# Segment sums of message passes as fp32 products with one-hots widened on GpSimd, and one root for two norms

## The diff under test

The segment sum takes the fp32 message as it is and the one-hots widened from bf16 to fp32: 8 fp32 products a step in place of 24 bf16 products, with no split of the message. GpSimd copies the one-hots of each group to fp32 (`hot_wide`, two copies a step) in place of its two subtractions, and each copy follows one of the two gathers. The sums of the first norm of one step and of the second norm of the step four before it lie side by side (`sizes`), so that one root and one reciprocal serve both. The buffer of one-hots comes free after the widening and not after the product. The blocks of VectorE, ScalarE and TensorE stand in another order.

```diff
-            rest = lb("rest", [P, 2 * GT, D], F32, 2)
-            piece2 = lb("piece2", [P, 2 * GT, D], BF16, 2)
-            stat = lb("stat", [P, 6, 2 * GT], F32, WA)
+            hot_wide = lb("hot_wide", [P, 2 * GT, P], F32, 2)
+            sizes = lb("sizes", [P, 3, 2, 2 * GT], F32, WA)
...
-            def top(x_):
-                return x_[:].bitcast(BF16)[:, :, 1:2 * D:2]
+            def norms(part):
+
+                if p := part(4):
+                    return p[0], p[2], p[2] - WA
+                if p := part(8):
+                    return p[0], p[2] + WA, p[2]
 
...
-                            at_least(sp, s["acc_ps"], n - WB8)
+                            at_least(sp, s["hot_wide"], 2 * (n - WB8))
...
-                    def tick(part):
-                        if p := part(9):
-                            h, st, n, nth = p
-                            pool.wait_ge(s["rest"], n)
-                            at_least(pool, s["acc_ps"], n - 2)
-                            pool.tensor_tensor(piece2[h % 2][:], rest[h % 2][:], top(rest[h % 2]),
-                                               ALU.subtract).then_inc(s["piece2"], 1)
+                    def gather(h, g):
+                        pool.indirect_dma_start(
+                            out=far_in[h % WA][:, g * GT:(g + 1) * GT, :].rearrange("p j f -> p (j f)"),
+                            out_offset=None, in_=spread_f, in_offset=bass.IndirectOffsetOnAxis(
+                                ap=gather_ids[h // WA][:, 2 * (h % WA) + g:2 * (h % WA) + g + 1], axis=0),
+                        ).then_inc(far_ready[h % WA], 16)
+
+                    def widen(h, g):
+                        pool.tensor_copy(hot_wide[h % 2][:, GT * g:GT * (g + 1), :],
+                                         hot[h][:, GT * g:GT * (g + 1), :]).then_inc(s["hot_wide"], 1)
+
+                    def tick(part):
                         if p := part(0):
                             h, st, n, nth = p
                             if h % WA == 0:
                                 pool.wait_ge(s["ids"], 2 * nth - (h < WA))
                             at_least(pool, s["z"], n - WA)
+                            pool.sem_inc(turn, 1)
+                            gather(h, 0)
+                        if p := part(8):
+                            h, st, n, nth = p
+                            if first:
+                                pool.wait_ge(s["hot"], n)
+                            else:
+                                pool.wait_ge(hot_in[h], 16 * nth)
+                            at_least(pool, s["acc_ps"], n - 2)
+                            pool.sem_inc(turn, 1)
+                            widen(h, 0)
+                        if p := part(0):
+                            h, st, n, nth = p
                             if h % WA == WA - 1 and not (isinstance(st, int) and st + 1 >= steps):
                                 take_ids(1 - h // WA, st + 1)
                             pool.sem_inc(turn, 1)
-                            for g in range(2):
-                                pool.indirect_dma_start(
-                                    out=far_in[h % WA][:, g * GT:(g + 1) * GT, :].rearrange("p j f -> p (j f)"),
-                                    out_offset=None, in_=spread_f, in_offset=bass.IndirectOffsetOnAxis(
-                                        ap=gather_ids[h // WA][:, 2 * (h % WA) + g:2 * (h % WA) + g + 1], axis=0),
-                                ).then_inc(far_ready[h % WA], 16)
+                            gather(h, 1)
                         if p := part(8):
-                            h, st, n, nth = p
-                            pool.wait_ge(s["message"], n)
-                            at_least(pool, s["acc_ps"], n - 2)
-                            pool.tensor_tensor(rest[h % 2][:], m[h % WA][:], top(m[h % WA]),
-                                               ALU.subtract).then_inc(s["rest"], 1)
+                            widen(p[0], 1)
 
                     if first:
                         pool.wait_ge(ids_in, 16)
                     take_ids(0, 0)
-                    rolling(pool, steps, WB8, 9, tick)
+                    rolling(pool, steps, WB8, 8, tick)
 
                 @block.vector
                 def _(dve):
-                    def tick(part):
-                        if p := part(5):
-                            h, st, n, nth = p
-                            dve.wait_ge(s["root1"], n)
-                            dve.reciprocal(stat[h % WA][:, 2, :], stat[h % WA][:, 1, :]).then_inc(s["rec1"], 1)
+                    for k in range(WA):
+                        dve.memset(sizes[k][:, 0, 1, :], 1.0).then_inc(s["sized"], 1)
+                    dve.wait_ge(s["sized"], WA)
+
+                    def tick(part):
+                        if p := part(8):
+                            h, st, n, nth = p
+                            dve.wait_ge(s["square2"], n)
+                            dve.tensor_reduce(sizes[h % WA][:, 0, 1, :], vv[:], AX, ALU.add).then_inc(s["sum2"], 1)
+                        if p := part(4):
+                            h, st, n, nth = p
+                            dve.wait_ge(s["square1"], n)
+                            dve.tensor_reduce(sizes[h % WA][:, 0, 0, :], zz[:], AX, ALU.add).then_inc(s["sum1"], 1)
+                        if first and (p := part(2)):
+                            h, st, n, nth = p
+                            dve.wait_ge(rec_in[h], 16 * nth)
+                            at_least(dve, s["hot"], n - 1)
+                            keys_in_window(dve, key_in, rec[h][:, :, :, DST_F:DST_F + 1].broadcast_to([P, 2, GT, 4]),
+                                           0, 2 * st, 2).then_inc(s["key"], 1)
+                            dve.wait_ge(s["key"], n)
+                            at_least(dve, s["hot_wide"], 2 * (n - WB8))
+                            at_least(dve, kept[h], 16 * (nth - 1))
+                            one_hots(dve, hot[h], key_in, 2 * GT).then_inc(s["hot"], 1)
+                        if p := part(3):
+                            h, st, n, nth = p
+                            dve.wait_ge(s["near"], n)
+                            dve.wait_ge(far_ready[h % WA], 32 * (2 * nth - (h < WA)))
+                            at_least(dve, s["relu_turned"], n - WA)
+                            dve.tensor_tensor(flat(z[h % WA]), BH[:], flat(far_in[h % WA]), ALU.add).then_inc(s["z"], 1)
                         if p := part(10):
                             h, st, n, nth = p
                             w = window_ids(mybir.EngineType.DVE, 0, 2 * st, 2)
...
                                 mark = s["acc_added" if g else "acc_first"]
                                 dve.tensor_tensor(row, row, BA[h % 2][:, g * D:(g + 1) * D], ALU.add).then_inc(mark, 1)
                                 dve.wait_ge(mark, n)
-                        if p := part(4):
-                            h, st, n, nth = p
-                            dve.wait_ge(s["square1"], n)
-                            dve.tensor_reduce(stat[h % WA][:, 0, :], zz[:], AX, ALU.add).then_inc(s["sum1"], 1)
+                        if p := norms(part):
+                            h, k, n = p
+                            dve.wait_ge(s["root"], k)
+                            dve.reciprocal(sizes[h % WA][:, 2, :, :], sizes[h % WA][:, 1, :, :]).then_inc(s["rec"], 1)
                         if p := part(8):
                             h, st, n, nth = p
-                            dve.wait_ge(s["square2"], n)
-                            dve.tensor_reduce(stat[h % WA][:, 3, :], vv[:], AX, ALU.add).then_inc(s["sum2"], 1)
-                        if first and (p := part(2)):
-                            h, st, n, nth = p
-                            dve.wait_ge(rec_in[h], 16 * nth)
-                            at_least(dve, s["hot"], n - 1)
-                            keys_in_window(dve, key_in, rec[h][:, :, :, DST_F:DST_F + 1].broadcast_to([P, 2, GT, 4]),
-                                           0, 2 * st, 2).then_inc(s["key"], 1)
-                            dve.wait_ge(s["key"], n)
-                            at_least(dve, s["acc_ps"], n - WB8)
-                            at_least(dve, kept[h], 16 * (nth - 1))
-                            one_hots(dve, hot[h], key_in, 2 * GT).then_inc(s["hot"], 1)
-                        if p := part(3):
-                            h, st, n, nth = p
-                            dve.wait_ge(s["near"], n)
-                            dve.wait_ge(far_ready[h % WA], 32 * (2 * nth - (h < WA)))
-                            at_least(dve, s["relu_turned"], n - WA)
-                            dve.tensor_tensor(flat(z[h % WA]), BH[:], flat(far_in[h % WA]), ALU.add).then_inc(s["z"], 1)
-                        if p := part(8):
-                            h, st, n, nth = p
-                            dve.wait_ge(s["root2"], n)
```

(98 more changed lines are left out.)

## The computation

```python
def _ln(x):
    m = jnp.mean(x, axis=-1, keepdims=True)
    v = jnp.mean(jnp.square(x - m), axis=-1, keepdims=True)
    return (x - m) * jax.lax.rsqrt(v + EPS)

def _ffn(x, w, b):
    return jax.nn.relu(_ln(x @ w + b))
...
for l in range(N_LAYERS):          # 3
    m = jnp.concatenate([x[dst], x[src], edge_features], axis=-1)   # 64 + 64 + 16
    m = _ffn(m, msg_w1[l], msg_b1[l])
    m = _ffn(m, msg_w2[l], msg_b2[l])
    agg = jax.ops.segment_sum(m, dst, num_segments=N_NODES)
    h = jnp.concatenate([x, agg], axis=-1)
    x = x + _ffn(h, upd_w[l], upd_b[l])
```

## Where the time went without the edit

| what | value |
|---|---|
| median of three runs | 10775.0 us (10772.78 to 10775.26) |
| profiled execution | 10773.35 us, span 10771.7 us |
| mean granted TensorE clock | 0.803 of full speed |
| TensorE busy | 7445.1 us (69% of the span) |
| TensorE weight loads busy | 6338.0 us (59%) |
| VectorE busy | 6626.6 us (62%) |
| ScalarE busy | 5801.4 us (54%) |
| GpSimd busy | 7512.4 us (70%) |

### One profiled run, no edit

How to read it: one execution, slowest core, us unless ns; L and a number is a source line. 1 busy time by engine, 2 the same in 40 slices (tenths; PEclk the granted TensorE clock), 3 DMA queues, 4 the chain that set the end, 5 groups by cost and what they waited for, 6 DMA issues and landing times. The chain is left out here.

```text
span 10771.7 us, 370369 instructions
## 1 busy us (share of the span) xinstructions
PE 7445.1 (69%) x126133; PEld 6338.0 (59%) x126134; DVE 6626.6 (62%) x16043; ACT 5801.4 (54%) x15784; POOL 7512.4 (70%) x9327
## 2 busy tenths in 40 slices
PE   6666666645587777787777877776778856445666
PEld 5444444434476666676666866666766646445566
DVE  7444444455538888447775367774389983654686
ACT  2555555545529999448886288883278952001000
POOL 2777777777647888558886488881079965774786
PEclk8555555555599999899998999997999989668767
DMA  6222222279996666585554955557999959667887
GB/s 241 70 66 70 66 70 66 66 249 320 258 360 207 203 203 202 191 301 170 170 169 112 366 176 171 170 150 215 402 291 274 275 176 346 195 194 249 293 257 201
DMA packets 1309923, 2215.99 MB, mean 206 GB/s; under 512 B 301035, under 2 KB 756988, under 8 KB 1282814
## 3 DMA queue, kind: packets, MB, share of 16 engines
q1 hardware_dynamic: 979550, 1174.10, 34.5%
q0 software_dynamic: 217824, 515.78, 16.9%
q10 hardware_dynamic: 112320, 523.03, 12.1%
HBM read 1321.38 MB, written 845.82 MB: 201 GB/s over the span
## 5 line engine op out<-in xcount | busy, mean ns | idle before, releaser
L638 POOL DMA_INDIRECT by_src<-sort_rec,slots x1560 | 1540.0, 987 | 651.2 <-issue 650.9
L1311 POOL DMA_INDIRECT NEAR<-spread_f,gather_ids_l x1368 | 1321.3, 966 | 338.7 <-issue 253.7
L1386 ACT ACTIVATE z_l<-z_l,stat_l 128x64 f32<-128x64 f32 x5472 | 1438.2, 336 | 0.0
L772 PE MATMUL bank<-hots_t 104*128 104x512 bf16 (+3 forms) x1568 | 612.2, 466 | 721.5 <-ACT junk L597 721.4
L1474 PE MATMUL bank<-m_l,NEAR 128*128 128x64 bf16 x5472 | 557.1, 193 | 514.2 <-issue 391.0
L1474 PEld LDWEIGHTS bank<-m_l,NEAR 128*128 128x128 bf16 x5472 | 491.7, 97 | 558.5 <-issue 549.6
L772 PEld LDWEIGHTS bank<-hots_t 104*128 104x128 bf16 x1568 | 217.4, 139 | 1020.4 <-ACT junk L597 833.4
L1320 POOL TENSOR_TENSOR rest_l<-m_l 128x512 f32<-128x512 f32 x684 | 716.0, 1047 | 136.7 <-DVE m_l L1374 128.0
L1486 PE MATMUL bank<-wm_diag,zr_t_l 128*128 128x128 f32 x5472 | 806.8, 291 | 0.0
L1486 PEld LDWEIGHTS bank<-wm_diag,zr_t_l 128*128 128x128 f32 x5472 | 674.3, 194 | 156.3 <-issue 156.3
L1300 POOL TENSOR_TENSOR piece_l<-rest_l 128x512 bf16<-128x512 f32 x684 | 710.9, 1039 | 59.9 <-POOL rest_l L1320 12.2
(11 more groups left out here) (384 smaller groups left out, 26633.7 us busy)
## 6 DMA issues: line engine op xcount, KB each, us to landing
spread_f<-unit_rows_a ACTq DMA_DIRECT2D x342, 512.0 KB, 5.9
hot_t_l<-dst_hots_t SPq DMA_DIRECT2D x456, 256.0 KB
NEAR<-dst_hots SPq DMA_DIRECT2D x456, 256.0 KB, 3.1
unit_hot_a<-src_hots_t SPq DMA_DIRECT2D x342, 256.0 KB, 4.1
dst_hots<-NEAR SPq DMA_DIRECT2D x228, 256.0 KB, 2.4
dst_hots_t<-hot_t_l SPq DMA_DIRECT2D x228, 256.0 KB, 2.1
NEAR<-dst_hots_t SPq DMA_DIRECT2D x114, 512.0 KB, 12.2
spread_f<-sum_unit_rows ACTq DMA_DIRECT2D x114, 512.0 KB, 6.0
```

Source lines behind the costliest of these rows:

```text
L638: pool.indirect_dma_start(out=by_src, out_offset=bass.IndirectOffsetOnAxis(ap=slots[h][:, j:j + 1], axis=0), in_=rec[h][:, j, :], in_offse ...
L772: pe.matmul(to, lhsT=cols[:, t * P:width], rhs=cols[:, 0:width], start=True, stop=False, skip_group_check=True)
L1311: pool.indirect_dma_start(out=far_in[h % WA][:, g * GT:(g + 1) * GT, :].rearrange("p j f -> p (j f)"), out_offset=None, in_=spread_f, in_o ...
L1386: last = act.activation(z[h % WA][:, t, :], z[h % WA][:, t, :], ACT.Relu, scale=stat[h % WA][:, 2, t:t + 1])
```

## A guess before measuring

TensorE was to replace GpSimd as the bound; 0.2 us less in 456 steps and 0.1 in 228 gave 91 + 23 = 114 us less. Expected 10660 us, between 10575 and 10790, with chance 0.73 of faster.

## Timing with the edit

New time over old: 1.0694, so slower.

The changed kernel takes 11517.71 us (median of 8 runs, 11500.74 to 11570.67) against 10774.7 us before (8 runs, 10770.81 to 10790.11). The ratio is 1.0694, with a 95% interval of 1.0678 to 1.0711: it is 6.9% slower.

A forecast was written before the change was run, and what follows sets the result against it.

The forecast's parts named there:

- The price of the fp32 segment sums: TensorE, each step: eight fp32 products as 16 instructions take 1.83 us, against 0.81 us for 24 bf16 products.
- GpSimd stopping to be the bound: GpSimd, each step: busy time falls from 4.02 us to 3.2 us with two copies in place of two subtractions.
- widening copy: GpSimd: one one-input copy of 512 elements takes 0.6 to 0.7 us, against some 1.04 us for a subtraction.
- TensorE as the new bound at 4.4 to 4.5 us a step: Passes two and three: TensorE's busy time rises by about 1.0 us to some 4.45 us and sets the step.
- 0.3 us of holes a step: Strongest opposing case: TensorE idles between groups, passes take 4.75 and 5.2 us a step, kernel about 10880 us; slower 0.17.
- Pass one was forecast at 4.9 us a step: Pass one: step falls from about 5.0 to 4.9 us, TensorE going from 3.87 to 4.9, ScalarE to 4.6.
- The joined root: ScalarE, each step: one small root fewer, put at 0.2 us.

## Afterwards

### Why the prediction was wrong

- **Main cause.** The changed kernel is 6.9% slower because its block order closes a ring of waits between TensorE and VectorE. TensorE's second product moved to the start of its tick, where it waits for a message that VectorE makes last in its own tick; VectorE's `z` of that tick waits for the `near` product, which TensorE now does behind the second product; and VectorE's additions into ACC moved between `z` and the message. Moving the additions back ahead of `z` alone brought 11517.7 us down to 10805.1 us; giving the kernel before those two moves alone took it from 10779.5 to 11757.1 us.
- **The price of the fp32 segment sums was nearly right.** The forecast put 16 instructions at 1.83 us; they were busy 1.99 us a step, and 1.92 us from their start to the next group's in the kernel with the additions moved back. Their weight loads are longer too: a median of 192 ns for an fp32 load against 97 ns for a bf16 one. How much of the price is due to the loads no run separates. The Trainium skill ("TensorE: Matmul & The Clock Gate", "Weight-path perf modes") says that the fast weight load is on for 128 weights only where the input is not fp32; the two medians agree with that.
- **GpSimd stopping to be the bound was right.** The forecast was 0.6 to 0.7 us for a widening copy; it took 0.657 us, against about 1.04 us for a subtraction of the same size with two inputs. The Trainium skill ("GPSIMD Engine Reference", "Engine selection") says that two-input operations are the slow ones there and that one-input ones run roughly at line rate; the two durations agree in their order. GpSimd's busy time fell by 543.6 us, and none of it reached the end.
- **TensorE as the new bound at 4.4 to 4.5 us a step was right as a capacity and wrong as a forecast.** With the additions moved back, and so the ring open, the step of pass two was 4.36 us in the timeline and 1003.0/227 = 4.42 us on average. In the changed kernel it was 1366.8/227 = 6.0 us in pass two and 5.9 in pass three. The step that failed is the one from busy time to step time. The forecast added up each engine's work and took the largest sum, TensorE's, as the step, and allowed 0.3 us of holes a step as its worst case. No term of it comes from the new order of the blocks and the waits around them. The holes before the bias product alone were 0.70 us a step, and a step at full clock took 5.16 to 5.5 us.
- **The clock was taken as full without a word, and it fell.** The granted clock was 0.84 to 0.88 in passes two and three of the changed kernel, against 0.98 to 0.99 before: TensorE spent part of the time at 1.2 GHz, where eight fp32 products of 128 columns took up to 2.08 us in place of 1.16 us. These products, the transposes and the `near` products lie in the ring, so the lower clock lengthens the step at once: in 160 us of the timeline of pass two, steps with a stretch at the low level took 6.65 to 7.1 us, those without 5.16 to 5.5 us, against 4.6 us before. So the loss of 322.5/227 = 1.4 us a step in pass two is part ring (0.6 to 0.9 us) and part clock (the rest; an estimate from those steps).
- **The clock fell with the ring, not with the fp32 segment sums.** With these products cut to 8 short bf16 ones in the same order, the granted clock was 0.69 and TensorE idled 2.4 us a step before the bias product; with all fp32 products and hardly a hole it was 1.00. The Trainium skill ("TensorE: Matmul & The Clock Gate", "A second HAM failure mode: psum-queue depth-cycling") tells of short idle times between groups of products that make the clock go up and down; passes two and three of the changed kernel agree, with holes of 0.63 to 1.05 us and the same eight products at 1.16 and at 2.08 us. But holes alone do not settle it. The kernel before holds 0.99 although TensorE idles 1.15 us a step, and with the two moves alone made in it, its pass one holds 0.99 with a hole of 1.15 us a step before the bias product, while its pass two is at 0.75 with 1.9 us. What tips the clock stays open.
- **Pass one was forecast at 4.9 us a step.** It took 1256.8/227 = 5.5 us at a clock of 0.98 to 0.99. With the additions moved back it took 1164.8/227 = 5.1 us, still more than the 5.0 before: so 92.0 of the 127.6 us that pass one lost come from the place of the additions, and 35.6 us stay, with TensorE still waiting 53.8/152 = 0.35 us a step for the message.
- **The joined root was put at 0.2 us of ScalarE a step, and gave less in pass two.** With the additions moved back, ScalarE was busy 850.4 us for 2674 instructions of pass two, 12 a step, so 3.82 us a step, against 3.87 before; in pass one it was 4.60 against 4.78. Over the whole program its busy time did not fall in the changed kernel (5809.5 us, and 5801.4 before). What the root alone is worth in time was not measured.

### What to carry to other kernels

When a change moves blocks within engines that work on several steps at once, as here, busy sums give only the lower bound of a step. Write down for each block what it waits for, whether that is made in the same tick or the one before, and what stands ahead of it; any path that comes back to its start after one tick is a ring, and its length is a bound as good as an engine's sum. Work taken out beside a ring turns into idle time, and the clock can fall with it: here 1.6 us less of segment sums a step made the kernel 636 us slower, with the granted clock down from 0.84 to 0.69 in pass two. Work taken out of the ring shortens the step at once: here 0.6 us of additions a step gave back 712.6/684 = 1.04 us, since the clock came back too. And a move that opens one ring can close another: with the second product put back at the end of TensorE's tick, passes two and three took 1022.1 and 1023.3 us, but pass one 1679.5 us.

### What the runs showed beyond that

The stage that comes after the message passes has the same code in all these kernels. From its first to its last of 228 messages it took 8785.6 - 7866.0 = 919.6 us before and 8812.1 - 7814.8 = 997.3 us in the kernel with the additions moved back, at a granted clock of 0.99 in both. Lines of before, then of that kernel (shortest, median and longest ns, first and last start):

```profile
L2066 DVE TENSOR_TENSOR gate_m<-bank_bf,stage_t x228: 671/677/690, 7866.0 to 8785.6; 128x512 f32<-128x512 f32 x114
...
L2049 DVE TENSOR_TENSOR gate_piece<-gate_rest x228: 416/419/881, 7867.9 to 8787.5; 128x256 bf16<-128x256 f32 x114
```

```profile
L2066 DVE TENSOR_TENSOR gate_m<-bank_bf,stage_t x228: 671/674/693, 7814.8 to 8812.1; 128x512 f32<-128x512 f32 x114
...
L2049 DVE TENSOR_TENSOR gate_piece<-gate_rest x228: 417/792/937, 7817.1 to 8814.0; 128x256 bf16<-128x256 f32 x114
```

That is 77.7 us more, and it outweighs the passes, which are 1129.2 + 1044.3 + 1043.2 - 1164.8 - 1003.0 - 1004.4 = 44.5 us shorter; the kernel ends 25.6 us later than before (10805.11 against 10779.53 us). Nearly all of it is one instruction: VectorE's subtraction that makes its half of `gate_piece` took 0.756 us on average in place of 0.426, which is 75 us over 227 steps, while `gate_m` took the same time. GpSimd makes the other half of `gate_piece` by a subtraction of its own. In the kernel with the additions moved back 184 of the 228 subtractions of VectorE ran beside that of GpSimd for a while, and took 0.83 us on average; the other 44 took 0.43 us. In the kernel before only 4 of 228 did, and not one of the other 224 took over 0.50 us. By these rows the two engines slow each other in this pair of subtractions (GpSimd's went from 0.623 to 0.694 us on average), and what an earlier stage changes is how often they meet; no run varied it alone. The changed kernel itself, with 36 such meetings, took 933.6 us for this stage. What sets that timing was not looked into.
